# Gathers in groups of six, each group waiting for the landing of the one ahead of it

**Trace summary.** One profiled execution on the slowest core, in us unless ns is written; L12 is line 12 of the kernel. 1 busy time (PEld: TensorE's weight loads), 2 busy tenths in 40 slices (PEclk: granted clock), 3 DMA queues, 4 the chain that ended last, 5 costly groups with the idle time before them and its releaser, 6 DMA issues.

```text
span 522.1 us, 6395 instructions
## 1 busy us (share of the span) xinstructions
PE 451.5 (86%) x2504; PEld 359.0 (69%) x2504; DVE 256.3 (49%) x272; ACT 228.3 (44%) x538; POOL 278.4 (53%) x295
## 2 busy tenths in 40 slices
PE   4888858489989999889979999889969999897867
PEld 3545658488656678788756778788746778885845
DVE  7798543165637335465627334466547335440400
ACT  3225335452242436862242336872252336834152
POOL 5777777777770177777750177777750177300000
PEclk8999997799969999999969999999989999999779
DMA  8811622222110022222110022222210012100000
GB/s 205 219 51 46 193 55 56 61 52 55 52 53 3 15 55 57 62 57 55 52 40 0 10 56 57 61 57 54 52 45 0 11 51 60 29 1 0 0 1 0
DMA packets 17292, 26.64 MB, mean 51 GB/s; under 512 B 8377, under 2 KB 10945, under 8 KB 17264
## 3 DMA queue, kind: packets, MB, share of 16 engines
q0 software_dynamic: 9216, 18.89, 13.7%
q1 hardware_dynamic: 8032, 7.34, 5.4%
q10 hardware_dynamic: 16, 0.01, 0.0%
HBM read 26.22 MB, written 0.01 MB: 50 GB/s over the span
## 4 chain that ended last, share of the span: by engine, by line
PE 76%; ACT 14%; DVE 5%; issue 4%; DMA 1%; POOL 0%; ACTq 0%; POOLq 0%; DVEq 0%
PE ring L356 25%; PE gram L388 23%; PE ring L425 8%; ACT xt L503 6%; PE ring L434 5%; PE ring L422 5%; DVE onehot L587 4%; ACT pairs L521 4%; PE ring L372 4%; PE idb L343 3%; ACT xt L489 2%; PE ring L411 1%; ACT A L510 1%; PE ring L443 1%; DMA out_y<-pairs 1%
## 5 line engine op out<-in xcount | busy, mean ns | idle before, releaser
L306 POOL DMA_INDIRECT rows<-in_tbl,ids_all x288 | 277.6, 964 | 170.1 <-PE ring L372 82.9
L587 DVE TENSOR_TENSOR onehot<-idb,vrow 125x2048 fp32r<-125x2048 f32 x64 | 144.1, 2287 | 98.4 <-PE idb L343 96.5
L388 PE MATMUL gram<-xt 128*128 128x104 f32 x1024 | 130.5, 283 | 12.0 <-ACT xt L503 10.9
L388 PEld LDWEIGHTS gram<-xt 128*128 128x128 f32 x1024 | 126.0, 200 | 15.7 <-ACT xt L503 12.8
L356 PE MATMUL ring<-onehot,table_hi 125*128 125x512 f32 x256 | 115.2, 450 | 15.4 <-DVE onehot L587 6.4
L356 PE MATMUL ring<-onehot,table_lo 125*128 125x512 f32 x256 | 106.8, 417 | 0.0
L602 DVE COPY A<-gram 32x208 f32<-32x208 f32 x64 | 32.1, 502 | 137.0 <-PE gram L388 136.8
L489 ACT COPY xt<-ring 128x512 f32<-128x512 f32 x32 | 33.4, 1044 | 125.0 <-PE ring L356 125.0
L503 ACT COPY xt<-ring 128x256 f32<-128x256 f32 (+1 forms) x144 | 77.3, 671 | 14.7 <-PE ring L372 12.6
L356 PEld LDWEIGHTS ring<-onehot,table_hi 125*128 125x128 f32 x256 | 52.0, 203 | 41.6 <-issue 16.8
L510 ACT COPY A<-gram 32x208 f32<-32x208 f32 x64 | 32.4, 510 | 62.0 <-PE gram L388 61.9
(11 more groups left out here) (38 smaller groups left out, 179.1 us busy)
## 6 DMA issues: line engine op xcount, KB each, us to landing
rows<-in_tbl,ids_all POOLq DMA_INDIRECT x288
w<-in_tbl SPq DMA_DIRECT2D x3, 448.0 KB
dense<-in_r_dense_features SPq DMA_DIRECT2D x16, 64.0 KB
w<-in_W_top SPq DMA_DIRECT2D x4, 256.0 KB, 3.0
h<-in_tbl SPq DMA_DIRECT2D x2, 448.0 KB
A<-in_tbl SPq DMA_DIRECT2D x2, 448.0 KB
w<-in_W_top SPq DMA_DIRECT2D x1, 512.0 KB
rows<-in_tbl SPq DMA_DIRECT2D x1, 448.0 KB
```

What stands on the lines that cost most here:

```text
L306: pool.indirect_dma_start(rows[:, i % ROWS, :], None, aps[f"tbl_{f}"], bass.IndirectOffsetOnAxis(ap=ids_all[:, k, f:f + 1].bitcast(U32), a ...
L388: last = pe.matmul(gram[:, s % 2, g // PER_BANK, col:col + QUAD * NA], four, XT[:, s0:s0 + QUAD, 0:NA], start=True, stop=True)
L587: dve.tensor_tensor(onehot[:, c], idb[0:VP].unsqueeze(1).to_broadcast([VP, KC, RS]), vrow[:, c * KC:(c + 1) * KC].unsqueeze(2).to_broadcas ...
```

**Old kernel.**

- median of 3 runs: 521.39 us (520.12 to 521.59)
- the profiled execution: 524.0 us, span of the trace 522.1 us
- TensorE matmul busy: 451.5 us (86% of the span)
- GpSimd busy: 278.4 us (53%), 277.6 us of it in 288 gathers, 964 ns each
- VectorE, ScalarE busy: 256.3 us (49%), 228.3 us (44%)
- gathers' queue: 18.89 MB in 9216 packets, 13.7% of the 16 DMA engines
- GpSimd waits for transposes: 82.9 us in 11 waits, the longest 28.9 us
- chain that ended last: TensorE 76%, ScalarE 14%, VectorE 5%, issue 4%, DMA 1%
- mean granted clock of TensorE: 0.944

**Reference program.**

```python
F = 26
_TRIU_I, _TRIU_J = np.triu_indices(F + 1, k=1)
e = jnp.stack([tbl_0[ids[:, 0]], tbl_1[ids[:, 1]], ..., tbl_25[ids[:, 25]]], axis=1)
combined = jnp.concatenate([dense[:, None, :], e], axis=1)
interactions = jnp.einsum('bfd,bgd->bfg', combined, combined)
z = jnp.concatenate([dense, interactions[:, _TRIU_I, _TRIU_J]], axis=1)
h = jnp.concatenate([z, dense], axis=1)
h = jnp.maximum(h @ W_top1 + b_top1, 0.0)      # 607 -> 512
h = jnp.maximum(h @ W_top2 + b_top2, 0.0)      # 512 -> 256
y = h @ W_top3                                 # 256 -> 1
```

**Patch.** Before every gather whose number is a multiple of six (except the first), GpSimd waits until all gathers issued so far have landed. When the gather is the first of a tile, the wait is for all 18 of the tile before. That makes 47 waits; eleven of them stand ahead of the last gather of the first round. Order, sizes, the buffer and the other waits stay.

```diff
+GROUP = 6
...
                     if i == 2 * NG:
 
                         pool.wait_ge(lo_ready, NRAW)
+                    if i and i % GROUP == 0:
+
+                        q, n = divmod(i, NG) if g else (k - 1, NG)
+                        pool.wait_ge(rows_landed[q % 3], 16 * (q // 3 * NG + n))
                     pool.indirect_dma_start(
                         rows[:, i % ROWS, :], None, aps[f"tbl_{f}"],
                         bass.IndirectOffsetOnAxis(ap=ids_all[:, k, f:f + 1].bitcast(U32), axis=0),
```

**Predicted.** The prediction took gathers to bound the kernel's first quarter, with GpSimd having slack in later rounds. It summed 521.4 + 15.4 (first-round waits) + 4 (loads) + 0.5 (later rounds) = 541.3 us, forecast 541, range 535 to 550 us.

**After the run.** Change in run time: +6.5%.

| | before | after |
|---|---|---|
| median | 521.34 us (520.12 to 523.48, 10 runs) | 555.6 us (551.4 to 558.42, 10 runs) |
| the profiled execution | 524.0 us, span 522.1 | 554.63 us, span 552.8 |
| ratio | | 1.0654, 95% interval 1.0622 to 1.0685 |

The change costs 34.3 us in the medians; 541 us were forecast, with 535 to 550 as the range.

The account below looks back on a forecast made before the run.

Parts of the forecast that it names:

- The first round has no slack: First round: eleven waits ahead of the fourth tile's last gather all lie on the path, 15.4 us.
- The waits among the loads: Waits during table loads (first 26 us) and weight load (52 to 65 us): 1 to 2 us more each, 4 us in all.
- The cost of one wait, 1.4 us: GpSimd at each sixth gather: about 1.6 us for the landing less 0.3 us gap, plus something for waking up.
- the 19.4 forecast for this round: First round: 15.4 us for eleven waits plus 4 us more for those among the loads.
- The slack of the later rounds: Later rounds: slack of 5.9 us nearly covers four waits, 5.6 us; 0 to 1 us for two rounds, 0.5 us summed.
- strongest way to no slowdown: First 26 us: fewer gathers in flight let table loads land sooner and lookups start earlier, giving 521 us; unchanged had chance 0.02.

**Why the forecast had the direction right and the size too small.**

**The main cause.** Waiting for the landing of the gathers just issued empties GpSimd's queue: about 1.6 us pass from the end of a gather to its landing, in which no other is issued. Each such wait takes 1.55 to 2.0 us of GpSimd's time, and in the first round all of it lands on the path. With the same kind of wait set one group back, so that six gathers stay in flight, the kernel took 522.17 us (ratio 1.0006, 0.9983 to 1.0029), against 555.6 us for the change. The Trainium skill, in DMA: Bandwidth & Descriptors, section Anatomy of one DMA — SWDGE (gpsimd) path, puts the fixed cost of such a transfer at about 2 us, most of it completion rather than setup. By that page a gather of 64 KB would take an estimated 2.0 + 65536/436000 = 2.15 us. Here the last gather of a tile takes 2.6 us from its start to TensorE's first load, and the measurement decides. Of it 0.94 us are GpSimd's own; the other 1.66 us hold the movement of the data and the completion, which the trace doesn't tell apart, so it agrees only in that the larger part comes after the setup. The same page's section Rules for kernel authors advises to issue early and wait late, which is what the run with the waits one group back bears out.

**The first round has no slack: held.** The forecast was that every wait ahead of the fourth tile's last gather lands on the path. With the 11 waits of the first round alone the kernel took 547.04 us, 25.3 more than before, and in the profile of the change TensorE reaches that tile 24.0 us late.

**The waits among the loads: named, but too small.** For the waits that fall among the table loads and the weight loads of the first 65 us I had allowed 4 us in all above the ordinary cost. The gaps ahead of gathers 6 and 30 were 6.73 and 4.10 us; against an ordinary 1.85 that is 4.9 + 2.25 = 7.1 us. These are the stretches of the kernel with the change in which the first waits fall; the second last column is the share of the DMA engines:

```profile
0.00:13.00 13.00, 5.58 (x21) 4.64 (x22) 9.45 (x8) 4.72 (x5) 6.99 (x13) 0.83 0.87 207
13.00:26.00 13.00, 11.19 (x38) 7.37 (x37) 9.52 (x5) 3.79 (x4) 5.46 (x6) 0.91 0.76 194
26.00:52.00 26.00, 22.10 (x89) 13.95 (x88) 24.21 (x14) 11.07 (x16) 16.48 (x17) 1.00 0.17 43
52.00:65.00 13.00, 7.24 (x28) 4.58 (x26) 5.41 (x4) 2.10 (x3) 7.07 (x8) 0.93 0.60 178
```

GpSimd stands before gather 6 from 12.3 to 19.0 us, across the stretches with 0.87 and 0.76, and before gather 30 from 55.2 to 59.3 us, in the one with 0.60. Between them, with 0.17, a wait costs 1.8 to 1.9 us. So only one wait falls wholly into the first 26 us, where the forecast had two or three. That the loads make them late is read from this and not tried with the loads moved. That the share was high was known beforehand; it had to be turned into a longer wait for one or two landings, not 1 to 2 us for each of several. Gathers that are less often stretched gave 2.7 us back, which the forecast had not.

**The cost of one wait, 1.4 us: the step that failed.** It was put together as 1.6 us for the landing, less the 0.3 us gap, with a little for waking up. That nearly fits a gather with a single wait ahead of it, which starts about 1.85 us after the end of the one ahead, 1.55 more than without the wait. But at gather 36 and from gather 48 on a second wait (for the tables' copies, or for a free place in the buffer) stands directly before the one for the landing, and the gap is 2.3 us, 2.0 more. With a memset between the two waits the gap was 1.8 to 2.0 us. The forecast took the wait's cost from how soon TensorE starts after a landing, and let the length of GpSimd's own restart go by. In the first round it is 5 x 0.45 = 2.2 us of the miss, and the single waits' 11 x 0.15 = 1.7 us more. With 3.1 us for the loads and the 2.7 us given back that is 4.3 of the 4.6 us between the 19.4 forecast for this round and the 24.0 measured. The rest lies at gather 42, whose single wait has a gap of 2.24 us in this profile, 0.4 above the ordinary; no run shows why.

**The slack of the later rounds: found, but overrun.** The forecast put 0.5 us here for all rounds together and nothing for TensorE's clock. It had the right place, the four waits between the free place in the buffer and the fourth tile's last gather, 4 x 1.4 = 5.6 us against a slack of 5.9. With 2.0 us they make 8, and TensorE waits 2.24 and 1.92 us. That a memset parts the two waits is enough to undo it: the kernel with a memset there took 546.96 us, with TensorE waiting 0 and 0.25 us at these tiles, where a memset behind them left 554.84 us. Each stall also costs more than its length: behind the two stalls the shift against the kernel before grows by another 1.2 and 1.1 us until the next round's first tile. TensorE's rows in the 24 us from the start of the second round's fourth tile, of the kernel before and after (the third last column is the granted clock):

```profile
221.00:245.00 24.00, 22.47 (x169) 20.21 (x168) 15.19 (x23) 11.79 (x28) 18.03 (x20) 1.00 0.21 56
```

```profile
247.00:271.00 24.00, 22.06 (x150) 19.87 (x151) 13.70 (x20) 9.79 (x20) 14.20 (x16) 0.93 0.16 42
```

The clock is 1.00 before, all at 2.4 GHz, and 0.93 after, so part of the stretch ran at 1.2 GHz, with the idle 2.24 us ahead of it; the first 16 products took 3.29 us there against 1.93 for the next. In all the later rounds cost 6.8 us in the profile (30.8 - 24.0) where 0.5 was forecast, and 7.7 us in the kernel that waits in the later rounds alone. This is the largest part of the miss: the forecast's term of 0.5 us failed because the wait's cost was too small and the lower clock had no price in it.

**The other side.** The forecast's strongest way to no slowdown was that fewer gathers in flight let the table loads land sooner and the lookups start earlier. Nothing of it showed: the first lookup began at 11.53 us (11.55 before) and the first tile's transposes behind the lookups at 46.43 us (46.49 before).

**What stays open.** The ten times spread by 7 us with the change, by 3.4 us before, and one more execution of the change took 549.49 us; 3.6 us of the 34.3 lie in which executions were profiled. By what two waits in succession hold up the gather by 0.45 us, while a memset put behind them started with TensorE's load, no row shows.

**What to carry to other kernels.**

A wait for the transfers just issued costs the issuing engine a full landing each time; a wait that leaves one group in flight cost nothing here, with six gathers (7.5 us of issuing) in flight and the landings counted per group. Multiply the cost of such a wait by the number that stand between the last point where the engine had slack and the point where its work is wanted, in each stage by itself: 11 of 47 waits made three quarters of the cost here, and 36 the rest. Where a slack is nearly used up on paper (5.6 of 5.9 us), take the stall as likely and price the lower clock behind it too.

**What was not expected of the hardware.**

- Measured from a memset put behind the waits, which starts with TensorE's load for the same landing, the gather starts 0.68 us later where two waits stand in succession and 0.24 us later behind a single one. A memset of 0.12 us between the two waits shortens the gap between gathers from 2.3 to about 1.85 us and made the kernel faster, 546.96 against 555.6 us. Two waits that are already met when GpSimd comes to them cost nothing (gap 0.3 us).
- GpSimd and TensorE see the same landing within 0.05 us of each other (125.83 and 125.78 us; 123.73 and 123.74 us).
- Among the table loads GpSimd stood for 6.73 us before a landing freed it, with the DMA engines 87% and then 76% busy, against 1.8 to 1.9 us with them 17% busy.
